# The FFN weights' rounding in two parts of 560 columns, the first part's powers ahead of silu of half 1

**Trace summary.** How to read it: one execution, slowest core, us unless ns; L and a number is a source line. 1 busy time by engine, 2 the same in 40 slices (tenths; PEclk the granted TensorE clock), 3 DMA queues, 4 the chain that set the end, 5 groups by cost and what they waited for, 6 DMA issues and landing times.

```text
span 77.1 us, 1542 instructions; the slowest of 8 cores (76.6 to 77.1 us)
## 1 busy us (share of the span) xinstructions
PE 68.1 (88%) x583; PEld 46.7 (61%) x584; DVE 67.2 (87%) x100; ACT 58.3 (76%) x100; POOL 57.1 (74%) x40
## 2 busy tenths in 40 slices
PE   2999699799999969989996997999997799999940
PEld 2334348324345426678763675889986599996930
DVE  0077999989999999899999999999999999999640
ACT  6009666997599999989839999987999998763000
POOL 5940029189699899999999999999999999360000
PEclk9999999999999999999999999999999999999999
DMA  0789990000145999997997000039500000000003
GB/s 3 224 179 242 365 418 34 0 0 0 38 52 95 308 340 299 261 327 174 325 258 280 29 8 0 0 113 238 195 6 0 0 0 8 0 0 0 0 19 117
DMA packets 5250, 9.56 MB, mean 124 GB/s; under 512 B 1526, under 2 KB 3292, under 8 KB 5116
## 3 DMA queue, kind: packets, MB, share of 16 engines
q1 hardware_dynamic: 4700, 9.46, 41.5%
q10 hardware_dynamic: 544, 0.02, 0.4%
HBM read 8.07 MB, written 1.41 MB: 123 GB/s over the span
## 4 chain that ended last, share of the span: by engine, by line
PE 32%; DVE 30%; ACT 19%; issue 10%; DMA 5%; DVEq 0%
PE turn_ps L820 8%; ACT dA_ps L369 8%; DVE hs L638 8%; ACT hT L376 6%; DVE conv_x L576 5%; DMA x_sb<-in_L_attn_x 5%; PE q_ps L996 4%; PE q_ps L991 3%; PE q_ps L879 3%; PE q_ps L843 3%; PE y_ps L843 2%; DVE q_ps L247 2%; DVE dbx L625 2%; DVE ffn_scale L247 2%; ACT L439 2%
## 5 line engine op out<-in xcount | busy, mean ns | idle before, releaser
L638 DVE TENSOR_TENSOR_SCAN hs<-dA_ps,dbx 128x512 f32<-128x512 f32 x30 | 34.9, 1206 | 0.6 <-ACT dA_ps L369 0.2
L791 POOL TENSOR_TENSOR dbx<-u,b_rows 128x1024 f32<-128x1024 f32 x13 | 30.8, 2404 | 0.1
L369 ACT ACTIVATE dA_ps<-dt,A_col 128x510 f32<-128x510 f32 x30 | 20.7, 700 | 2.0 <-DVE hs L638 1.9
L820 PE MATMUL turn_ps<-ident,hs 128*128 128x128 f32 x112 | 16.0, 285 | 1.2 <-ACT hT L376 1.0
L376 ACT COPY hT<-turn_ps 128x512 f32<-128x512 f32 x28 | 15.3, 597 | 1.4 <-PE turn_ps L820 1.4
L820 PEld LDWEIGHTS turn_ps<-ident,hs 128*128 128x128 f32 x112 | 14.1, 195 | 3.3 <-ACT hT L376 2.3
L248 POOL TENSOR_TENSOR fp_quotients<-fp_values,ffn_scale 128x1120 f32<-128x1120 f32 x1 | 2.1, 2101 | 6.3 <-DVE ffn_scale L246 6.3
L885 PE MATMUL q_ps<-ident 128*128 128x512 f32 x6 | 5.3, 1052 | 1.5 <-POOL ident L736 1.5
L537 DVE BATCH_NORM_STATS2 stats<-x_sb 128x6 f32<-128x128 f32 x4 | 0.9, 281 | 4.4 <-DMA x_sb<-in_L_attn_x 4.4
L879 PE MATMUL q_ps<-xnT,inT 128*128 128x512 f32 x8 | 4.1, 609 | 0.7 <-ACT xnT L394 0.7
L843 PE MATMUL y_ps<-hT,c_diag 128*32 128x128 f32 x128 | 4.4, 278 | 0.2 <-DMA c_diag<-c_diag_dram 0.2
(11 more groups left out here) (151 smaller groups left out, 136.2 us busy)
## 6 DMA issues: line engine op xcount, KB each, us to landing
b_rows<-bc_rows_dram SPq DMA_DIRECT2D x9, 512.0 KB, 7.9
c_diag_dram<-c_diag SPq DMA_DIRECT2D x1, 1024.0 KB, 5.8
c_diag<-c_diag_dram SPq DMA_DIRECT2D x1, 768.0 KB, 5.5
b_rows<-bc_rows_dram SPq DMA_DIRECT2D x2, 256.0 KB, 6.3
x_sb<-in_L_attn_x SPq DMA_DIRECT2D x1, 256.0 KB, 3.6
in_nat<-in_L_attn_in_proj_w SPq DMA_DIRECT2D x1, 256.0 KB, 4.0
dtw_nat<-in_L_attn_dt_proj_w SPq DMA_DIRECT2D x1, 256.0 KB, 4.9
xp_nat<-in_L_attn_x_proj_w SPq DMA_DIRECT2D x1, 256.0 KB, 5.1
```

What stands on the lines that cost most here:

```text
L369: act.activation(cols(dA_bank(m)[:, :]), cols(dt[:, half, :]), ACT.Exp, scale=A_col[:, half, s:s + 1]).then_inc(exp_done, 1)
L638: dve.tensor_tensor_scan(out=hs[n % 3][:, TOK * j:TOK * j + TOK], data0=dA_bank(m)[:, :], data1=dbx[n % 3][:, j, :], initial=0.0, op0=ALU. ...
L791: pool.tensor_tensor(dbx[n % 3][:, 2 * p:2 * p + 2, :], u[:, half, :].unsqueeze(1).broadcast_to([P, 2, TOK]), b_rows[:, SG * sg + 2 * p:SG ...
L820: last = pe.transpose(turn_ps[q % 2][:, o * P:o * P + P], cols[:, 4 * q + o, :], ident[:, :])
```

**Starting point.**

- time, median of 3 runs: 78.81 us (78.8 to 79.44)
- the profiled execution's own time: 78.95 us
- its span, slowest core (all cores): 77.1 us (76.6 to 77.1)
- PE busy: 68.1 us, 88%
- DVE busy: 67.2 us, 87%
- ScalarE (ACT) busy: 58.3 us, 76%
- GpSimd (POOL) busy: 57.1 us, 74%
- chain that ended last, by engine: PE 32%, DVE 30%, ACT 19%, issue 10%, DMA 5%
- granted TensorE clock, by core: 0.998 to 1.0

**Reference program.**

```python
xn = _layernorm(x)                       # x: 16 x 256 x 128, float32
x = x + mamba(xn, ...) + ffn(xn, w_gate, w_up, w_down)

# mamba: d_inner 256 (two halves of 128), 16 states
x_in, z = split(xn @ in_proj_w.T)
x_in = silu(causal_conv4(x_in) + conv_b)
delta_in, B, C = split(x_in @ x_proj_w.T)
delta = softplus(delta_in @ dt_proj_w.T + dt_proj_b)
h = exp(delta * A) * h + delta * B * x_in       # scan over the sequence
y = sum_s(h * C) + D * x_in
mamba = (y * silu(z)) @ out_proj_w.T

# ffn: every matrix and its input are rounded to FP4 in blocks of 16
def fp4_quant_dequant(x):
    scale = maximum(max(abs(block)) / 6, 1e-12)
    return _GRID[searchsorted(_MID, abs(x / scale))] * sign(x) * scale
ffn = fp4_linear(silu(fp4_linear(xn, w_gate)) * fp4_linear(xn, w_up), w_down)
```

**Patch.** On ScalarE the powers of the first 560 of the 1120 columns are made ahead of silu of half 1, and those of the other 560 in the place where all were made before. GpSimd clamps and adds each part as it comes. The subtraction and the scaling are as before; the counts of `qw_p` that others wait for go up by two.

```diff
@@ ScalarE
             act.wait_ge(moved_small, 1)
+            act.wait_ge(qw_p, 1)
+            step_of(act, powers[:, 0:WQ // 2], ffn_q[:, 0:WQ // 2]).then_inc(qw_s, 1)
             silu_x(1)
             act.wait_ge(turned_delta, 1)
             act.copy(deltaT[:, :, :].rearrange("p c e -> p (c e)"), dA_ps[0][:, :]).then_inc(moved_deltaT, 1)
-            act.wait_ge(qw_p, 1)
-            step_of(act, powers[:, 0:WQ], ffn_q).then_inc(qw_s, 1)
+            step_of(act, powers[:, WQ // 2:WQ], ffn_q[:, WQ // 2:WQ]).then_inc(qw_s, 1)
             silu_x(0)
@@ GpSimd
             last.then_inc(D_ready, 1)
-            pool.wait_ge(qw_s, 1)
-            pool.tensor_scalar(ffn_step, powers[:, 0:WQ], STEP_TOP, ROUND, ALU.min, ALU.max).then_inc(qw_p, 1)
-            pool.wait_ge(qw_p, 2)
-            pool.tensor_tensor(ffn_q, ffn_step, ffn_q, ALU.add).then_inc(qw_p, 1)
-            pool.wait_ge(qw_p, 3)
+            for i in range(2):
+                part = slice(i * (WQ // 2), (i + 1) * (WQ // 2))
+                pool.wait_ge(qw_s, i + 1)
+                pool.tensor_scalar(ffn_step[:, part], powers[:, part], STEP_TOP, ROUND, ALU.min, ALU.max).then_inc(qw_p, 1)
+                pool.wait_ge(qw_p, 2 * i + 2)
+                pool.tensor_tensor(ffn_q[:, part], ffn_step[:, part], ffn_q[:, part], ALU.add).then_inc(qw_p, 1)
+            pool.wait_ge(qw_p, 5)
             pool.wait_ge(u_done[0], 1)
             pool.tensor_tensor(ffn_q, ffn_step, ffn_q, ALU.subtract).then_inc(qw_p, 1)
-            pool.wait_ge(qw_p, 4)
+            pool.wait_ge(qw_p, 6)
@@ PE
             def turn_gate_up(m):
-                pe.wait_ge(qw_p, m + 5)
+                pe.wait_ge(qw_p, m + 7)
...
             def turn_down():
-                pe.wait_ge(qw_p, 7)
+                pe.wait_ge(qw_p, 9)
```

**Effect.** New time over old: 1.0034, so close to no change.

| | before | after |
|---|---|---|
| time, median of 22 runs each | 78.98 us | 79.25 us |
| ratio after / before | | 1.0034, 95% interval 1.0019 to 1.005 |
| the profiled execution's own time | 78.95 us | 79.26 us |
| its span, slowest core (all cores) | 77.1 us (76.6 to 77.1) | 77.1 us (76.5 to 77.1) |
| its time less its longest span | 1.85 us | 2.16 us |

The change makes the kernel 0.3% slower. That is small, but it lies outside the interval of no change, and the spans don't show it: the profiled executions differ by 0.31 us in time and not at all in the longest span.

A forecast was written before the change was run, and what follows sets the result against it. It took the weights' rounding itself to bound nothing, but a chain of waits between ScalarE, PE and DVE. 0 to 0.2 us gained and 0.1 lost summed to about zero: 78.8 us, range 78.3 to 79.4.

The forecast's parts named there:

- ScalarE hides the split: On ScalarE: the split adds 0.2 to 0.3 us busy time, mostly paid by starting earlier; silu of half 1 0.45 late.
- The u product no longer stands behind GpSimd's addition: On DVE: u took 1.59 us behind GpSimd's 2.56 us addition, such products take 0.69; it ends 0.8 us earlier.
- Little of it reaches the scans, as PE's spread rows of B come later: At the first dbx product: PE spreads b rows only near 21.07, so 0 to 0.2 of the 0.8 us is gained.
- The sum is about zero.: Whole kernel: 0 to 0.2 us gained at the scans, 0.1 lost in PE and ScalarE; within 1% given 0.75.
- The strongest way to slower: bc_copies and its store slip over 0.1 us, GpSimd's dbx products carry it on: 79.7 us; slower by over 1% 0.13.

**Why the prediction was wrong: the sum counted only what a core's span holds.**

The prediction was 78.8 us, no change. Measured were 79.25 us for 78.98, a ratio of 1.0034 (1.0019 to 1.005). The time lies inside the stated range, but the forecast was no change, and the kernel became slower, clear of the interval.

**The main cause of the measured outcome** is two more instructions in GpSimd's program. They lengthen the remainder, the device time less the longest of the eight core spans, by about a quarter of a microsecond: from 1.81 to 2.06 us. The rest of the change shortens the work inside the spans by 0.13 us (one execution of each kernel; by a second execution of the changed kernel 0.07). The remainder as a mean of the runs, and the time as a ratio to the kernel before, with its 95% interval:

| kernel | more on ScalarE | more on GpSimd | remainder, us | first tap to last addition, us | time, ratio to before |
|---|---|---|---|---|---|
| before (25, 13 and 15 runs, three chips) | 0 | 0 | 1.81, 1.80, 1.81 | 63.81 | |
| after (22 runs) | 1 | 2 | 2.06 | 63.68 | 1.0034 (1.0019 to 1.005) |
| after, beside the kernel before (10 runs) | 1 | 2 | 2.02 | 63.74 | 1.0017 (0.9991 to 1.0044) |
| parts kept, powers in the old place (10) | 1 | 2 | 2.06 | 63.88 | 1.005 (1.0012 to 1.0087) |
| before + 3 idle instructions at the programs' ends (10) | 1 | 2 | 2.10 | 63.79 | 1.0045 (1.0015 to 1.0075) |
| before + 1 on ScalarE (9) | 1 | 0 | 1.81 | 63.79 | 1.0005 (0.9976 to 1.0034) |
| before + 2 on GpSimd (9) | 0 | 2 | 1.97 | 63.80 | 1.0004 (0.9976 to 1.0032) |
| after, two of GpSimd's other instructions merged away (10) | 1 | 0 | 1.79 | 63.66 | 0.9988 (0.996 to 1.0016) |

(The first tap is the first multiply-add of the convolution, the last addition that into the output, both on DVE. Their column is the mean of the 8 cores of one execution, with a standard error of 0.01 to 0.05 us.) Adding the three instructions where they do nothing brought the cost. Taking two other instructions off GpSimd, with the change in place, took it away. That it is GpSimd's two and not ScalarE's one rests on the remainder: with GpSimd's two alone it rose by 0.17 us (standard error 0.045), with ScalarE's one alone not at all. The time of these two kernels, of 9 runs each, doesn't separate them.

The two parts don't make up all of the measured difference. A quarter lost and 0.07 to 0.13 gained make 0.12 to 0.18 us. In the ten runs beside the kernel before the mean time was 0.12 us longer; in the 22 runs it was 0.24 us longer. Which part the further 0.1 us belongs to isn't shown, as the spans of before in those 22 runs aren't known.

Point by point:

- *ScalarE hides the split.* It said that silu of half 1 starts 0.45 us late, silu of half 0 hardly at all, and that PE hands on 0.1. Counted from the first tap, silu of half 1 started 0.28 us later on the mean of the cores, silu of half 0 0.05 earlier, and the first softplus 0.04 earlier. The split is hidden, as was said; silu of half 1 was 0.17 less late than forecast, and the 0.1 was not there.
- *The u product no longer stands behind GpSimd's addition.* Right: on core 2 it took 0.72 us for 1.59, and on the mean of the cores it ended 0.93 earlier (0.8 was said). With the weights still rounded in two parts, but all powers made in their old place, it took 1.65 again, ending 0.55 us after GpSimd's addition. The Trainium skill (SBUF — State Buffer, section "SBUF: two separate sides") has VectorE and GpSimd hold a shared pair of ports by an exclusive lock, VectorE with two SBUF inputs among the cases. The traces agree: u reads two tiles in SBUF, and it took 1.59 us with GpSimd's addition beside it and 0.72 after that addition's end.
- *Little of it reaches the scans, as PE's spread rows of B come later.* Right: DVE idled 0.70 us for PE there, and the first scan came 0.11 us earlier (0 to 0.2 was said). From the start of u to the first scan went 5.28 to 5.46 us before and 5.20 to 5.30 after, over the cores.
- *"The sum is about zero."* The failed step. The sum had 0 to 0.2 gained and 0.1 lost, all inside the span, and was taken for the sum of the time. The 1.8 us of the device time that lie outside the longest span were held constant without a reason, and they rose by about 0.25 us. The parts inside were off by only a tenth. That the time still fell in the range is the range's width, 1.1 us, and not a sign that the path was right.
- *The strongest way to slower, by a later store of the B rows and GpSimd's run of products behind it.* It did not happen. The copy of the rows started 0.02 us earlier, and the first rows landed 0.49 us earlier than in the execution of before, on the mean of the cores. That need not be the change's doing: the kernels with only idle instructions added had them 0.35 to 1.09 us earlier than before, too, by one execution of each.

What stays open: where outside the spans the quarter of a microsecond lies, since the profile shows nothing there; whether it is a step or grows with each instruction (one more on GpSimd was not tried); whether ScalarE's instruction adds to it once GpSimd's two are there (2.10 us for the three, 1.97 for GpSimd's two); why it varies from run to run, from 1.74 to 2.20 us in the 61 runs with two more on GpSimd; and whether the number of instructions counts or the room that they take, which here go together.

**What to carry to other kernels.**

Before the traces are read for the cause of a difference of some tenths of a microsecond, take the longest core span from the device time of each run. If that remainder moved, no wait in the profile explains that part of the difference, and spare instructions at the end of an idle engine's program test it. Where GpSimd's work is cut into parts for a small gain, it is worth trying to merge as many other instructions of its program: here a gain of about 0.1 us inside was bought with some 0.25 us outside, and merging two took the cost back. That another kernel has this cost isn't shown. And an earlier result is worth only what its next user isn't waiting for otherwise: of 0.93 us on u, 0.11 reached the scans.

**What the runs showed of the hardware that was not expected.**

- Two instructions on GpSimd of 0.13 us together, run some 5 us before the last addition and waited for by nobody, lengthened the device time outside the longest span from 1.80 to 1.97 us, though the time itself not measurably; the same two with one on ScalarE gave 2.10 for 1.81. One instruction of ScalarE alone gave 1.81.
- The remainder is far steadier than the time: over the 25 runs of the kernel before it was 1.75 to 1.86 us, while the time went from 78.50 to 79.62. A shift of a quarter of a microsecond shows in it within a few runs.
- With two more instructions on GpSimd it is longer and less steady. In the 72 runs of kernels without them it was 1.74 to 1.87 us; of the 61 runs with them 57 had 1.90 us or more. The other four, at 1.74 to 1.83, all had a longest span of 77.5 us or more.
- From one event on, the eight cores agree closely: first tap to last addition was 63.64 to 63.74 us over the cores of the changed kernel and 63.72 to 63.97 over those of the kernel before. Most of what makes the spans differ by 0.6 us lies before the first tap (10.56 to 11.00 us in the changed kernel) and behind the last addition (2.14 to 2.53).
